# Two chained recurrences: round 3 one slot later, round 4 behind the first layer

**Trace summary.** How to read it: one execution, slowest core, us unless ns; L and a number is a source line. 1 busy time by engine, 2 the same in 40 slices (tenths; PEclk the granted TensorE clock), 3 DMA queues, 4 the chain that set the end, 5 groups by cost and what they waited for, 6 DMA issues and landing times.

```text
span 95.9 us, 3697 instructions; the slowest of 8 cores (93.9 to 95.9 us)
## 1 busy us (share of the span) xinstructions
PE 73.6 (77%) x1418; PEld 60.7 (63%) x1418; DVE 65.7 (68%) x293; ACT 60.4 (63%) x252; POOL 15.7 (16%) x41
## 2 busy tenths in 40 slices
PE   4689999999999999769977855979568687667110
PEld 1189899888878877558776754967456476455000
DVE  0010877547778999899738336499999999998300
ACT  6032323678886877748644357378979799799900
POOL 3000014334344333314323100000000000000000
PEclk9999999999999999999999999999999999999955
DMA  1994000000000000000000000000000000013100
GB/s 18 279 220 147 0 0 7 0 7 3 7 0 3 7 0 7 0 0 7 0 7 7 0 0 0 7 0 3 0 7 0 3 0 0 7 55 109 55 14 0
DMA packets 1604, 2.36 MB, mean 25 GB/s; under 512 B 176, under 2 KB 944, under 8 KB 1584
## 3 DMA queue, kind: packets, MB, share of 16 engines
q1 hardware_dynamic: 1584, 2.10, 7.9%
HBM read 1.58 MB, written 0.52 MB: 22 GB/s over the span
## 4 chain that ended last, share of the span: by engine, by line
PE 36%; DVE 32%; ACT 15%; issue 7%; DMA 5%; DVEq 0%; ACTq 0%
PE acc L264 18%; PE gates_bank L264 15%; DVE mixed L678 10%; DMA first_sb<-first_dram 5%; DVE gated L668 4%; DVE slopes L684 3%; DVE mixed L651 3%; ACT h L451 3%; DVE moves L702 2%; DVE mixed L641 2%; DVE h L706 2%; ACT unused_gates L502 2%; ACT unused L496 2%; ACT gates_bank L491 1%; ACT h L446 1%
## 5 line engine op out<-in xcount | busy, mean ns | idle before, releaser
L264 PE MATMUL gates_bank<-h,w1h_sb 128*64 128x128 f32 x512 | 35.3, 277 | 10.8 <-ACT h L451 6.0
L264 PEld LDWEIGHTS gates_bank<-h,w1h_sb 128*64 128x64 f32 x512 | 27.4, 137 | 15.4 <-ACT h L451 10.7
L264 PE MATMUL acc<-h,wh_flat 128*64 128x64 f32 x528 | 22.9, 230 | 2.5 <-DVE acc L630 1.8
L264 PEld LDWEIGHTS acc<-h,wh_flat 128*64 128x64 f32 x528 | 18.9, 140 | 7.0 <-ACT h L436 4.6
L678 DVE SCALAR_TENSOR_TENSOR mixed<-h,leak,gated 128x64 f32<-128x64 f32 x64 | 15.3, 284 | 0.6 <-ACT h L451 0.6
L451 ACT ACTIVATE h<-mixed 128x64 f32<-128x64 f32 x64 | 13.0, 224 | 3.4 <-DVE mixed L678 2.8
L436 ACT ACTIVATE h<-acc 128x128 f32<-128x128 f32 x30 | 8.3, 276 | 8.6 <-PE acc L264 8.1
L630 DVE COPY acc<-xw 128x128 f32<-128x128 f32 x35 | 10.2, 291 | 4.3 <-ACT h L436 3.6
L651 DVE SCALAR_TENSOR_TENSOR mixed<-h,leak,mixed 128x64 f32<-128x64 f32 x52 | 12.3, 282 | 1.0 <-ACT h L446 0.8
L491 ACT ACTIVATE gates_bank<-pre 128x256 f32<-128x256 f32 x28 | 10.7, 385 | 0.5
L641 DVE TENSOR_TENSOR mixed<-gates_bank,z 128x256 f32<-128x256 f32 x16 | 6.8, 427 | 5.5 <-ACT gates_bank L471 5.5
(11 more groups left out here) (71 smaller groups left out, 71.1 us busy)
## 6 DMA issues: line engine op xcount, KB each, us to landing
first_sb<-first_dram SPq DMA_DIRECT2D x1, 388.0 KB, 4.3
out_dram<-out_cols SPq DMA_DIRECT2D x3, 128.0 KB, 1.7
wh_flat<-wh_dram SPq DMA_DIRECT2D x1, 256.0 KB, 4.9
fourth_sb<-fourth_dram SPq DMA_DIRECT2D x1, 256.0 KB, 5.6
w1z_sb<-w1z_dram SPq DMA_DIRECT2D x1, 256.0 KB, 5.9
w1h_sb<-w1h_dram SPq DMA_DIRECT2D x1, 256.0 KB, 6.1
third_sb<-third_dram SPq DMA_DIRECT2D x1, 128.0 KB, 4.8
out_dram<-out_cols SPq DMA_DIRECT2D x2, 64.0 KB, 1.6
```

What stands on the lines that cost most here:

```text
L264: done = nc.tensor.matmul(out_rows[TILE * i:TILE * (i + 1)], w[:, c, o * P + TILE * i:o * P + TILE * (i + 1)], rows, start=start, stop=Fal ...
```

**Starting point.**

| | before |
|---|---|
| median of 3 runs | 97.79 us (97.38 to 98.28) |
| time of the profiled execution | 97.82 us |
| its span on the slowest core | 95.9 us (all cores 93.9 to 95.9) |
| TensorE matmul busy | 73.6 us (77%) |
| VectorE busy | 65.7 us (68%) |
| ScalarE busy | 60.4 us (63%) |
| GpSimd busy | 15.7 us (16%) |
| chain that ended last | PE 36%, DVE 32%, ACT 15%, issue 7%, DMA 5% |

**Task.**

```python
def step0(prev_h, xw_t):                   # layer 0: xw = x @ Wx + b, over 512 time steps
    next_h = jnp.tanh(xw_t + prev_h @ Wh)
x = x + layer0(x, cond)                    # z, the input of layer 1

def step1(h, z_t):                         # layer 1; leak = 1 - alpha
    gate = jax.nn.sigmoid(h @ Wh.T + z_t @ Wz.T + b)
    h_new = jnp.tanh(h * leak + gate * z_t)
x = x + layer1(cond, x)
```

**Patch.** Up to slot 21 the order stays, but for the gates of round 3, which come one slot later. In slot 22 no step of layer 1 is made; round 3's steps go to slots 23 to 30 and round 2's `next_starts` goes behind the seed of slot 23. Round 4 loses its two steps in the shared part: all of its eight go behind the last slot, in halves by column block (`late_step1`, `mix_late`). Its z products are two slots a piece from slot 26 (piece 0 in 26 and 27, 1 in 28 and 29, 2 in 30 and 31), its h products start in slot 29, and z's piece 3 comes before h's piece 2. The copies, sigmoids and seeds of ScalarE are reordered to match.

```diff
--- before.py
+++ after.py
@@ -34,6 +34,15 @@
 
 
 X_AHEAD = [(t + 3) % STEPS for t in range(-LEAD, -1)] + [(1 - LEAD) % STEPS, (2 - LEAD) % STEPS]
+
+
+
+
+def beside(t):
+    since = t - LAG
+    if since >= SLOPED * STEPS:
+        since = since - 1 if since > SLOPED * STEPS else -1
+    return (since // STEPS + 1, since % STEPS) if 0 <= since < 3 * STEPS else (0, 0)
 
 
 def place(j):
@@ -374,20 +383,15 @@
                     if o == 1:
                         done.then_inc(summed1, 1)
 
-                if t == 26:
-                    final_z(0, [0])
-                if t == 27:
-                    final_z(0, [1])
-                if t == 28:
-                    final_h(0, [0])
-                if t == 29:
-                    final_h(0, [1])
-                    final_z(1, [0])
-                if t == 30:
-                    final_z(1, [1])
-            final_h(1)
+                if 26 <= t:
+                    final_z((t - 26) // PIECE, [(t - 26) % PIECE])
+                if 29 <= t < 31:
+                    final_h(0, [t - 29])
+                if t == 31:
+                    final_h(1, [0])
+            final_h(1, [1])
+            final_z(3)
             for p in range(2, PIECES):
-                final_z(p)
                 final_h(p)
             for n in range(5, ROUNDS + 2):
                 for p in range(PIECES):
@@ -522,45 +526,47 @@
                     seed_bias(3)
                     act.wait_ge(mixed_ready, NC)
                     nc.scalar.activation(start1(1)[:, :, 1:CHUNKS], whole(together)[:, :, 0:CHUNKS - 1], ACT.Tanh).then_inc(begun, 1)
-                since = t - LAG
-                if 0 <= since < 3 * STEPS:
-                    n, k = since // STEPS + 1, since % STEPS
+                n, k = beside(t)
+                if n:
                     step1(n, k)
 
                     if n == SLOPED and k > 0:
                         square(k - 1)
                     if n == SLOPED and k == 0:
                         square_last()
-                since = t - (LAG - 2)
-                if 0 <= since < 3 * STEPS:
-                    n, p = since // STEPS + 1, since % STEPS // PIECE
-                    if since % PIECE == 0:
-                        if n == 1:
-                            keep(p)
-                        gate_in_place(n, p)
-                    else:
-                        seed1(n, p)
-                if t == 28:
+                if t < LAG + SLOPED * STEPS - 2:
+                    since = t - (LAG - 2)
+                    if since >= 0 and since % PIECE == 0:
+                        if since < STEPS:
+                            keep(since // PIECE)
+                        gate_in_place(since // STEPS + 1, since % STEPS // PIECE)
+                    elif since >= 0:
+                        seed1(since // STEPS + 1, since % STEPS // PIECE)
+                elif t in (21, 23, 25, 27):
+                    gate_in_place(3, (t - 21) // PIECE)
+                elif t in (22, 24, 26):
+                    seed1(3, (t - 22) // PIECE)
+                elif t == 28:
                     keep(0, last=True)
-                if t == 29:
-                    gate_in_place(4, 0)
-                if t == 30:
-                    step1(4, 0)
+                elif t == 29:
+                    seed1(3, 3)
+                elif t == 30:
                     keep(1, last=True)
-                if t == 31:
-                    step1(4, 1)
+            gate_in_place(4, 0)
+            keep(2, last=True)
+            late_step1(0)
             gate_in_place(4, 1)
+            late_step1(1)
+            seed1(4, 0)
             late_step1(2)
-            seed1(4, 0)
-            keep(2, last=True)
+            keep(3, last=True)
             late_step1(3)
             gate_in_place(4, 2)
             seed1(4, 1)
             late_step1(4)
-            keep(3, last=True)
+            gate_in_place(4, 3)
             late_step1(5)
             seed1(4, 2)
-            gate_in_place(4, 3)
             late_step1(6)
             open_gate(5, 0)
             seed1(4, 3)
@@ -654,7 +660,10 @@
 
             def mix_late(k):
                 for c in range(NC):
-                    dve.wait_ge(h1_ready, h1_done(4, k - 1, c))
+                    if k == 0:
+                        dve.wait_ge(starts_ready, NC * 3 + c + 1)
+                    else:
+                        dve.wait_ge(h1_ready, h1_done(4, k - 1, c))
                     if c == 0:
                         dve.wait_ge(gated_ready, job(4, k // PIECE))
                     nc.vector.scalar_tensor_tensor(acc0[c][:, 0:CHUNKS], before1(4, k)[:, c, :], leak[:, c:c + 1], ring(4, k // PIECE)[:, k % PIECE, c, :],
@@ -748,38 +757,37 @@
                     for c in range(NC):
                         first_start = nc.vector.tensor_scalar(whole(together)[:, c, :], z[:, STEPS - 1, c, :], first_gate[:, c:c + 1], None, ALU.mult)
                     first_start.then_inc(mixed_ready, NC)
-                since = t - 1 - LAG
-                if since == -1:
+                if t == LAG:
                     gate_z(1, 0)
-                if since == 0:
+                if t == LAG + 1:
                     dve.wait_ge(begun, 2)
                     dve.sem_inc(starts_ready, NC)
-                if since >= 0:
-                    n, k = since // STEPS + 1, since % STEPS
+                if t == LAG + SLOPED * STEPS + 1:
+                    next_starts(SLOPED)
+                    gate_z(SLOPED + 1, 0)
+                n, k = beside(t - 1)
+                if n:
                     mix(n, k)
-                    behind = since + 1
-                    if behind % PIECE == 0 and behind < 3 * STEPS:
-                        gate_z(behind // STEPS + 1, behind % STEPS // PIECE)
                     if n == SLOPED and k > 0:
                         add_slope(k - 1)
+                    if k % PIECE == 1 and (k < STEPS - 1 or n < SLOPED):
+                        gate_z(n + (k + 1) // STEPS, (k + 1) % STEPS // PIECE)
                     if n == SLOPED and k == STEPS - 1:
                         add_slope(k)
                         dve.wait_ge(newton, STEPS)
                         slope_starts(n)
                     elif n > SLOPED and k == 2:
                         slope_starts(n)
-                    if k == STEPS - 1:
+                    if n < SLOPED and k == STEPS - 1:
                         next_starts(n)
-                        if n == 3:
-                            gate_z(4, 0)
+            next_starts(3)
+            gate_z(4, 0)
             n = 4
-            mix(n, 1)
-            for k in range(2, STEPS):
-                if k % PIECE == 0:
-                    gate_z(n, k // PIECE)
-                if k == 2:
-                    dve.wait_ge(h0_known, h0_done(L0_STEPS - 1))
+            dve.wait_ge(h0_known, h0_done(L0_STEPS - 1))
+            for k in range(STEPS):
                 mix_late(k)
+                if k % PIECE == 1 and k < STEPS - 1:
+                    gate_z(n, (k + 1) // PIECE)
                 if k == 2:
                     slope_starts(n)
                 if k == 5:
```

**Effect.** The kernel now needs 5.0% less time.

The changed kernel took 93.83 us (median of 4 runs, 92.51 to 94.68) against 98.03 us for the kernel before (4 runs, 97.38 to 98.89). The ratio is 0.9503 with a 95% interval of 0.9354 to 0.9652: 4.9 us less, between 3.4 and 6.3.

What follows compares the result with a forecast made beforehand. Bound by chains through ScalarE, VectorE and TensorE waiting in program order. Last first-layer tanh near 51.6 us, round 4's last step near 60.0 against round 5's starts at 63.04: about 2.8 us less after allowance, 95.0 us, range 94.1 to 96.4.

Steps and rivals of the forecast that it cites:

- Round 4: After the first layer: z products summed early, h products ahead, ScalarE the bound; from near 52.4 us, last step near 60.0.
- early products: Round 4: three of the four z products are summed by the end of the first layer.
- 7.1 us of its work: ScalarE in round 4: eight steps at 0.41 us and some ten copies and sigmoids at 0.38 us.
- 0.5 us of filling: Round 4's first fill, some 0.5 us on top of ScalarE's 7.1 us.
- The Newton update and slot 23: Slot 23: VectorE's seed goes ahead of moves and scans; of TensorE's 1.44 us wait, 0.4 us is left as gain.
- Slots 29 to 31: First layer's end: two waits go, three more half products join slots 30 and 31; last tanh 52.71 to near 51.6 us.
- the wait for the copy: Last slots: TensorE's 0.91 us wait for a copy of the z sums goes.
- the wait for the scans: Slot 31: its wait for VectorE's scans goes; no separate size given.
- the half products which join them: Slots 30 and 31: three more half products join, each under 0.66 us.
- The strongest way to the other side: Round 4's pieces keep waiting, slot 22 takes the slots' gain, two steps add some 0.8 us each: 99.4 us; slower 0.03.
- an allowance for waits: Whole sum: a little taken off for waits in order, leaving about 2.8 us of gain.

**Why the prediction was right in direction and too small.**

It was forecast that the kernel gets faster, by 2.8 us to 95.0 us with a range of 94.1 to 96.4; the median was 93.83 us, just under the range, and the stages of the trace add to 4.81 us of gain.

The main cause of the outcome is round 4, with half of the gain, though the stretch now holds all eight of its steps instead of six: from the last tanh of the first layer to the starts of round 5 it took 10.33 us before and 7.94 after. What did it is mostly the order of ScalarE's work, which lets TensorE sum a piece's gates while ScalarE and VectorE are still at the piece before. Before, its copy of a piece's z sums stood behind steps that waited for the piece ahead, so copy, h product, sigmoid and gate multiply of each piece ran one after another, with sigmoids 3.47 us apart (pieces 1 and 2). After, the copies stand ahead of the steps and these sigmoids are 2.17 us apart. With only ScalarE's old order put back into the changed kernel, that stretch took 10.48 to 11.51 us, by core, and the whole kernel 96.21 us (ratio to before 0.992, 0.9821 to 1.0018). With only the z products of pieces 1 to 3 put back to late places it took 8.71 us, 0.76 more than in the changed kernel.

Point by point:

- **Round 4.** The forecast was that early products leave ScalarE as the bound, with 7.1 us of its work and 0.5 us of filling, and 8.4 us from the start of the last tanh to the end of the last step. It measured 8.03 us, and 7.94 us to the starts of round 5. That the pieces would no longer wait for each other's sums was right; that ScalarE's work is the bound was not. From the first sigmoid to the end of the last step, 7.86 us, ScalarE was busy for 6.03 us, since rows that follow at once overlap by some 0.1 us and so can't be added up, and it waited 1.8 us in four waits for VectorE's mixes. A piece goes through sigmoid, gate multiply, mix and step in turn, and the next sigmoid stands behind that. So the work was put 1.1 us too high and this wait at nothing, and that 7.6 comes near 7.86 is in part luck. The first sigmoid started 0.17 us after the last tanh and not 0.8, since its product was already summed. And the forecast named the early products first, where the order of the copies is the larger part.
- **The Newton update and slot 23.** The forecast was that 0.4 us of a wait of 1.44 is left as gain, the rest taken by ScalarE's seed standing ahead of the tanh. The slot gained 0.47, but not all of it this way: with round 3 put back into slots 22 to 29 it cost 0.35 us more and no stage up to round 5 grew by over 0.04; the other 0.12 comes from the changed order of slope and gate multiply, which took 0.12 us off this slot when it was the only change.
- **Slots 29 to 31.** The forecast left about 0.7 us of gain for them (1.11 up to the last tanh, less slot 23's 0.4); they took 3.74 us instead of 4.87. That the wait for the copy and the wait for the scans go was right; that the half products which join them cost a large part of it back was wrong. Slot 30 was 1.34 us both times, and slot 31 went from 1.51 to 1.34 with two half products in front of its tanh instead of one. By these rows a half product costs a slot only about 0.28 us (1.34 against 1.06), and not 0.66. With the first h product put back by one slot the three took 4.34 us, so 0.60 of the 1.13 us comes from that one place.
- **The step that failed: round 2's slots were left out of the sum.** The prediction gave slots 16 to 22 nothing. In them the change also puts VectorE's slope multiply ahead of its gate multiply, which the prediction doesn't speak of. They gained 0.82 us, the largest term that was missing. Before, VectorE was busy for 5.83 of 6 us there (33 to 39 us) and so set the pace, with slots 19 and 20 in 2.42 us; its slope multiply, which reads two operands from SBUF, ran while GpSimd added z, also from SBUF, and took 0.49 and 0.36 us in turn instead of 0.28. Put ahead of the gate multiply it starts before GpSimd's add. With this exchange alone in the kernel before, the stage took 7.58 us instead of 8.36, 0.78 less; with GpSimd's adds left out and the old order kept, 7.85, and the slopes took 0.28 us. So contention with GpSimd is shown for 0.51 us of the 0.78, 0.18 us more lies in a first slope that still took 0.46 us beside an add that was kept, and 0.09 us stays open. The Trainium skill ("SBUF — State Buffer", Who interferes with whom) states that a VectorE instruction with two SBUF inputs contends with a GpSimd instruction that reads SBUF, and that the order of issue decides who blocks. This trace agrees for the slopes: one that started 0.10 us into an add took 0.49 us, one that started 0.20 us ahead of an add 0.28. The add behind that one kept its 0.46 us, so an add that is held for a slope isn't shown.
- **The strongest way to the other side**, that the pieces of round 4 go on waiting for each other, did not come about, but is what the kernel does when ScalarE's order isn't changed with the products: TensorE then waits 1.66 and 2.05 us for the copies of pieces 2 and 3.

The range was too narrow for such a sum. Of the 2.0 us missing, 0.82 were the slots left out, about 0.5 the other slots of the first layer, 0.5 round 4, and 0.2 an allowance for waits that was taken off.

**What to carry to other kernels.**

When an engine runs its program in order, an instruction that only feeds another engine (here a copy of sums that TensorE waits for) can be worth placing ahead of instructions that wait for something, even where those are the ones on the visible chain; look for it by asking what stood in front of the releaser, not only who released. Where VectorE is busy without gaps, an exchange of two of its instructions can change the time, as here, where one reads two SBUF operands while GpSimd is reading too (0.78 us of 8.36): compare the longest and the shortest row of the same operation. A diff's small reorderings need their own line in the sum. And the rows of a busy engine overlap, so a sum of their lengths is more than its time: 7.1 us forecast against 6.03 here.

**What the runs showed of the hardware.**

- A slope multiply on 128 by 126 elements took 0.28 us alone and, when it had started 0.10 to 0.25 us into GpSimd's add, ended about 0.15 us after the add's end: 35.57 + 0.49 against 35.46 + 0.45, and 37.02 + 0.36 against 36.77 + 0.46. It was held for the add and not slowed in proportion. One that started in the last 0.05 us of an add, in the kernel after, took 0.29. The pair of `moves`, also with two operands in SBUF, took 0.59 us beside an add in slot 23 of the kernel after (39.60 + 0.59, the add 39.53 + 0.45) and 0.36 us at the start of round 5, where GpSimd was idle: the change leaves that contention in place. The mixes, with one operand in SBUF and one in PSUM, kept about 0.28 us each in rounds 1 to 3 of these kernels (282 to 283 ns in the mean, 291 at most).
- In the kernel with ScalarE's old order in round 4, TensorE's granted clock fell to 0.50 in the middle of the kernel. On core 1 TensorE had been busy for 0.51, 1.09 and 0.68 us of three stretches of 2 us, and the clock was 1.00, 1.00 and 0.65 in them. The stretch to round 5 then differed from core to core, 10.48 to 11.51 us, where it agreed within 0.02 us in the kernels before and after, whose clock stayed at 1.00. A chain that waits a little longer than another can so lose more than its waits: 0.89 us on core 1 against core 4.
